# First stage of a four-block kernel: batch 2's queries ahead of its Gram product, normalisers earlier and in one matmul, two key-sum buffers

## The edit

- `HEAD`: N follows KV for batch 1 and S for batch 2; batch 2's four Q products, S and N come before its Gram product and KV.
- S has a key-sum buffer for each batch, and GpSimd no longer waits for the other batch's S.
- N's rows hold the sums twice, so that the reciprocal's high and low part stand in different partitions of one tile (`rec2`), and BC is one matmul instead of two.
- KV computes only the two 64x64 blocks of a head pair that are used, in half-width matmuls on two column groups, instead of 128x128 products that VectorE then masked.
- The input comes in four loads with a semaphore each; the first key weights are split before the first normalisation, their low part by VectorE, and the high part of the normalised input by ScalarE.
- GpSimd makes the constant tables after the first key sum, not before the first block; `pick` takes eight selects instead of four.
- SyncE's small loads follow the loop over the slices.

```diff
         q = [at(f"q{b}", [P, CH, SL], F32, l0) for b in range(B)]
         q_hi = [at(f"q_hi{b}", [P, CH, SL], F32R, l0) for b in range(B)]
         q_lo = [at(f"q_lo{b}", [P, CH, SL], F32R, l0) for b in range(B)]
-        in_kv = [l0[0]]
         kv = [at(f"kv{b}", [P, CH, P], F32, l0) for b in range(B)]
-        pick = at("pick", [P, CH, P], F32, in_kv)
         kvo_hi = [at(f"kvo_hi{b}", [P, CH, D], F32R, l0) for b in range(B)]
+        in_kvo = [l0[0]]
+        pick = at("pick", [P, CH, P], F32, in_kvo)
         kvo_lo = [at(f"kvo_lo{b}", [P, CH, D], F32R, l0) for b in range(B)]
-        ksum = at("ksum", [P, SL], F32, in_xn)
+        ksum = [at(f"ksum{b}", [P, SL], F32, w) for b, w in enumerate((in_xn, l0))]
         ksum_t = at("ksum_t", [P, 2, SL], F32, l0)
 
         nk = [at(f"nk{b}", [P, CH * 34], F32, in_xn) for b in range(B)]
         rec = at("rec", [P, P], F32, in_xn)
-        rec_hi = [at(f"rec_hi{b}", [P, SL], F32R, w) for b, w in enumerate((in_xn, l0))]
-        rec_lo = [at(f"rec_lo{b}", [P, SL], F32R, w) for b, w in enumerate((in_xn, l0))]
+        rec_hi = at("rec_hi", [P, P], F32R, in_xn)
+        rec_sgn = at("rec_sgn", [P, P], F32, in_xn)
+        rec2 = [at(f"rec2_{b}", [P, SL], F32R, w) for b, w in enumerate((in_xn, l0))]
 
 
         me = [here[0]]
...
 
 
         HEAD = [("Q", 0, j) for j in range(2, CH)] + [("G", 0, c) for c in range(KC)] + [("S", 0, 0)]
-        HEAD += [("KV", 0, 0)] + [("G", 1, c) for c in range(KC)] + [("N", 0, 0)]
-        HEAD += [("Q", 1, 0), ("Q", 1, 1), ("S", 1, 0), ("Q", 1, 2), ("Q", 1, 3), ("KV", 1, 0), ("N", 1, 0)]
+        HEAD += [("KV", 0, 0), ("N", 0, 0)] + [("Q", 1, j) for j in range(CH)] + [("S", 1, 0), ("N", 1, 0)]
+        HEAD += [("G", 1, c) for c in range(KC)] + [("KV", 1, 0)]
         TAIL = [("BC", 0, 0), ("KVO", 0, 0), ("K+", 0, 0), ("BC", 0, 1), ("KVO", 0, 1), ("K+", 0, 1), ("BC", 0, 2),
                 ("KVO", 1, 0), ("OUT", 0, 0), ("K+", 0, 2), ("BC", 0, 3), ("KVO", 1, 1), ("OUT", 0, 1), ("K+", 0, 3),
                 ("BC", 1, 0), ("OUT", 0, 2), ("K+", 1, 0), ("BC", 1, 1), ("OUT", 0, 3), ("K+", 1, 1),
...
 
         def sync_program(sp):
             xv = a["L0_attn_hidden_states"].rearrange("b (t p) d -> p (b t) d", p=P)
-            for half in range(2):
-                load(sp, x[:, half * TB:(half + 1) * TB, :], xv[:, half * TB:(half + 1) * TB, :], x_loaded)
+            for i in range(NT // 2):
+                load(sp, x[:, 2 * i:2 * i + 2, :], xv[:, 2 * i:2 * i + 2, :], x_loaded[i])
             cols = {n: a[f"L0_attn_W{n}"].rearrange("(c p) n -> p c n", p=P) for n in "kqv"}
             rows = a["L0_attn_Wo"].rearrange("(j p) n -> p j n", p=P)
             stage = {"k": wk_f, "q": wq_f, "v": wv_f, "o": wo_f}
...
                 if s:
                     sp.wait_ge(product, made(s - 1, ("KVO", 1, 1)))
                 load(sp, stage["o"][:], rows[:, s * CH:(s + 1) * CH, :], w_loaded["o"])
-                if s == 1:
-                    small_loads(sp)
+            small_loads(sp)
             for p in range(1, BLOCKS):
                 if p != 2:
                     sp_moe(sp, p // 2)
...
                             pattern=[[-1, P]], channel_multiplier=1).then_inc(consts, 1)
             for half in range(2):
                 pool_rstd(pool, 0, 0, half)
-            weight_lo("k", 0)
             weight_lo("q", 0)
-
+            pool_l0(pool, link, weight_lo)
+            for p in range(1, BLOCKS):
+
+                norms = [(1, p - 1, 0), (1, p - 1, 1), (0, p, 0), (0, p, 1)]
+                for of, block_, half in norms if p != 3 else [norms[i] for i in (0, 2, 1, 3)]:
+                    pool_rstd(pool, of, block_, half)
+                if p == 2:
+                    pool_l1_loop(pool, link)
+                if p != 2:
+                    pool_moe(pool, p // 2)
+            for half in range(2):
+                pool_rstd(pool, 1, BLOCKS - 1, half)
+
+        def tables(pool, link):
+
+            g = nc.gpsimd
             link(g.memset(below[:], 1.0))
             g.affine_select(out=below[:], in_=below[:], compare_op=ALU.is_gt, fill=0.0, base=0,
                             pattern=[[1, P]], channel_multiplier=-1).then_inc(consts, 1)
 
             link(g.memset(pick[:], 0.0))
-            for t in range(TB):
-                ins = g.affine_select(out=pick[:], in_=pick[:], compare_op=ALU.not_equal, fill=1.0, base=-32 * t,
-                                      pattern=[[-2, CH], [-1, 2], [0, P // 2]], channel_multiplier=1)
-                if t < TB - 1:
-                    link(ins)
+            for row0 in range(0, P, 32):
+                for part in range(2):
+                    ins = g.affine_select(out=pick[:], in_=pick[:], compare_op=ALU.not_equal, fill=1.0,
+                                          base=-row0 - NORMS * part,
+                                          pattern=[[-2, CH], [-1, 2], [0, P // 2]], channel_multiplier=1)
+                    if (row0, part) != (P - 32, 1):
+                        link(ins)
             ins.then_inc(consts, 1)
 
             link(g.memset(up_to[:], 1.0))
...
             g.memset(onesb[:], 1.0).then_inc(consts, 1)
             for l in range(2):
                 g.memset(router[l][:], 0.0).then_inc(consts, 1)
-            pool_l0(pool, link, weight_lo)
-            for p in range(1, BLOCKS):
-
-                norms = [(1, p - 1, 0), (1, p - 1, 1), (0, p, 0), (0, p, 1)]
-                for of, block_, half in norms if p != 3 else [norms[i] for i in (0, 2, 1, 3)]:
-                    pool_rstd(pool, of, block_, half)
-                if p == 2:
-                    pool_l1_loop(pool, link)
-                if p != 2:
-                    pool_moe(pool, p // 2)
-            for half in range(2):
-                pool_rstd(pool, 1, BLOCKS - 1, half)
 
         def pool_rstd(pool, of, p, half):
 
...
                 g.tensor_tensor(xn_lo[:, sl], xn[:, sl], xn_hi[:, sl].bitcast(F32), ALU.subtract).then_inc(split_lo, 1)
             pool.wait_ge(split_lo, 2)
             for b in range(B):
-                for zero in (nk[b], rec_hi[b], rec_lo[b]):
+                for zero in (nk[b], rec2[b], kv[b]):
                     g.memset(zero[:].bitcast(F32), 0.0).then_inc(rec_zeroed, 1)
             for s in range(NS):
                 for b in range(B):
 
                     pool.wait_ge(dve_done, dve_through(s, ("K", b, TB - 1)))
                     hi, lo = k_hi[b][:].bitcast(F32), k_lo[b][:].bitcast(F32)
+                    if s:
+                        pool.wait_ge(product, made(s - 1, ("S", b, 0)))
                     if s or b:
-                        pool.wait_ge(product, made(s, ("S", 0, 0)) if b else made(s - 1, ("S", 1, 0)))
+                        pool.wait_ge(ksum_ready, s * B + b)
                     link(g.tensor_tensor(ksum_t[:], hi[:, 0:2], hi[:, 2:4], ALU.add))
-                    link(g.tensor_tensor(rest_of(lo)[0], lo[:, 0], lo[:, 1], ALU.add))
+                    link(g.tensor_tensor(ksum[b][:], lo[:, 0], lo[:, 1], ALU.add))
                     link(g.tensor_tensor(ksum_t[:, 1], ksum_t[:, 0], ksum_t[:, 1], ALU.add))
                     link(g.tensor_tensor(ksum_t[:, 0], lo[:, 2], lo[:, 3], ALU.add))
-                    link(g.tensor_tensor(ksum_t[:, 0], ksum_t[:, 0], ksum[:], ALU.add))
-                    g.tensor_tensor(ksum[:], ksum_t[:, 0], ksum_t[:, 1], ALU.add).then_inc(ksum_ready, 1)
+                    link(g.tensor_tensor(ksum_t[:, 0], ksum_t[:, 0], ksum[b][:], ALU.add))
+                    g.tensor_tensor(ksum[b][:], ksum_t[:, 0], ksum_t[:, 1], ALU.add).then_inc(ksum_ready, 1)
+                    if (s, b) == (0, 0):
+                        tables(pool, link)
                 if s + 1 < NS:
                     weight_lo("k", s + 1)
                     weight_lo("q", s + 1)
-
-        def rest_of(_):
-            return [ksum[:]]
 
         def pool_moe(pool, l):
             g = nc.gpsimd
...
                 for j in range(2):
                     v.memset(same_head[i * HC:(i + 1) * HC, j * HC:(j + 1) * HC], float(i == j)).then_inc(const_casts, 1)
 
-            def stats(src, half, make=None, y_before=0):
+            def stats(src, half, make=None, y_before=0, loaded=None):
 
                 of = int(src is y)
                 tiles = range(half * TB, (half + 1) * TB)
...
 
 
             for half in range(2):
-                dve.wait_ge(x_loaded, 32)
-                stats(x, half)
+                stats(x, half, loaded=x_loaded)
+            dve.wait_ge(w_hi_ready["k"], 1)
+            v.tensor_tensor(wk_lo[:], wk_f[:], wk_hi[:].bitcast(F32), ALU.subtract).then_inc(w_lo_ready["k"], 1)
             for i in range(4):
                 turn_lo(i)
-            for half in range(2):
-                dve.wait_ge(xn_ready, (half + 1) * TB)
-                sl = slice(half * TB, (half + 1) * TB)
-                v.tensor_copy(xn_hi[:, sl], xn[:, sl]).then_inc(split_hi, 1)
             dve_l0(dve, link, mark, settle)
```

(58 more changed lines are left out.)

## The program it belongs to

```python
q = relu(x @ Wq);  k = relu(x @ Wk);  v = x @ Wv          # per head, (b, h, s, 64)
kv = einsum('bhsd,bhse->bhde', k, v)
qkv = einsum('bhsd,bhde->bhse', q, kv)
key_sum = k.sum(axis=2)
normalizer = clip(einsum('bhsd,bhd->bhs', q, key_sum), 1e-06, None)[..., None]
out = (qkv / normalizer) reshaped to (b, s, 2048) @ Wo + bo
```

## The kernel as it stood

| | us |
|---|---|
| median of 3 runs (lowest to highest) | 738.49 (737.87 to 738.69) |
| the profiled execution's own time | 735.94 |
| its span in the trace | 734.2 |
| TensorE matmul busy (share of the span) | 621.0 (85%) |
| VectorE busy | 400.7 (55%) |
| ScalarE busy | 333.6 (45%) |
| GpSimd busy | 207.9 (28%) |

### Profiler output for the unedited kernel

How to read it: one execution, slowest core, us unless ns; L and a number is a source line. 1 busy time by engine, 2 the same in 40 slices (tenths; PEclk the granted TensorE clock), 3 DMA queues, 4 the chain that set the end, 5 groups by cost and what they waited for, 6 DMA issues and landing times.

```text
span 734.2 us, 11176 instructions
## 1 busy us (share of the span) xinstructions
PE 621.0 (85%) x4068; PEld 408.8 (56%) x4068; DVE 400.7 (55%) x904; ACT 333.6 (45%) x666; POOL 207.9 (28%) x304
## 2 busy tenths in 40 slices
PE   3999958999999986699972899999999999489990
PEld 1877846788878876356641444444444445246650
DVE  3426600662374158532227788988989855442235
ACT  5413302343233121623312549898898884622321
POOL 3981503341614401161342121311101100141331
PEclk9999988999999999599995789999999999799995
DMA  5100790020020001931413000000000000841213
GB/s 176 54 1 29 150 130 38 29 87 1 5 97 1 1 1 47 298 115 36 114 59 97 0 1 1 3 1 2 2 1 2 1 2 1 271 146 56 90 48 121
DMA packets 40741, 42.53 MB, mean 58 GB/s; under 512 B 7600, under 2 KB 36144, under 8 KB 40688
## 3 DMA queue, kind: packets, MB, share of 16 engines
q1 hardware_dynamic: 38480, 35.77, 17.6%
q0 software_dynamic: 2208, 6.04, 2.3%
HBM read 30.77 MB, written 11.03 MB: 57 GB/s over the span
## 4 chain that ended last, share of the span: by engine, by line
PE 65%; DVE 11%; POOL 6%; ACT 6%; DMA 5%; SPq 3%; issue 3%; ACTq 0%; POOLq 0%; DVEq 0%
PE psum L1335 8%; PE psum L1365 8%; PE psum L1061 7%; PE psum L289 6%; PE psum L291 6%; PE psum L290 6%; PE psum L1092 4%; PE psum L1319 4%; SPq L330 3%; ACT pr L1232 2%; DVE stat L610 2%; PE psum L996 2%; POOL sorted_x L565 2%; PE psum L1291 2%; PE psum L917 1%
## 5 line engine op out<-in xcount | busy, mean ns | idle before, releaser
L1457 DVE TENSOR_REDUCE mx<-psum 128x1 f32<-128x512 f32 x256 | 158.9, 683 | 18.4 <-PE psum L1335 17.7
L1232 ACT ACTIVATE pr<-psum 128x512 f32<-128x512 f32 x256 | 138.9, 599 | 25.5 <-PE psum L1350 24.9
L1335 PE MATMUL psum<-kT,qT 32*128 32x512 f32 x256 | 81.5, 512 | 3.2 <-DVE mx L1457 1.9
L1365 PE MATMUL psum<-pr,vals 128*32 128x256 f32 x1024 | 77.9, 389 | 0.0
L1350 PE MATMUL psum<-qT,kT 32*128 32x512 f32 x256 | 65.9, 492 | 0.2 <-DVE qkv L1439 0.2
L1335 PEld LDWEIGHTS psum<-kT,qT 32*128 32x128 f32 x256 | 35.4, 188 | 50.3 <-issue 23.4
L889 ACT ACTIVATE sg<-psum 128x256 f32<-128x256 f32 x46 | 17.6, 383 | 96.9 <-PE psum L1061 62.6
L787 DVE TENSOR_TENSOR h<-sg,psum 128x256 f32<-128x256 f32 x46 | 19.3, 421 | 72.9 <-ACT sg L889 72.9
L917 PE MATMUL psum<-ident,xn_id 128*128 128x128 f32 x64 | 15.7, 406 | 50.4 <-ACT xn_id L830 50.2
L1061 PE MATMUL psum<-w_gu,xgT 128*128 x120 | 56.4, 592 | 0.0
L571 POOL DMA_INDIRECT routed_y<-yr,xg x30 | 28.8, 959 | 84.0 <-DVE yr L795 84.0
(11 more groups left out here) (198 smaller groups left out, 1401.5 us busy)
## 6 DMA issues: line engine op xcount, KB each, us to landing
w_gu<-in_L_ffn_gate_w SPq DMA_DIRECT2D x16, 256.0 KB, 5.8
w_gu<-in_L_ffn_up_w SPq DMA_DIRECT2D x16, 256.0 KB, 5.9
w_d<-in_L_ffn_down_w SPq DMA_DIRECT2D x16, 256.0 KB, 5.8
xg<-sorted_x SPq DMA_DIRECT2D x30, 128.5 KB, 2.1
sorted_x<-zeros SPq DMA_DIRECT2D x30, 128.0 KB, 6.1
wk_f<-in_L_attn_Wk SPq DMA_DIRECT2D x4, 512.0 KB, 5.8
wq_f<-in_L_attn_Wq SPq DMA_DIRECT2D x4, 512.0 KB, 6.6
wv_f<-in_L_attn_Wv SPq DMA_DIRECT2D x4, 512.0 KB, 3.6
```

Source lines behind the costliest of these rows:

```text
L1232: nc.scalar.activation(pr[d % 3][:, j], s2_bank(d, j), ACT.Exp, scale=SCALE).then_inc(exp_ready, 1)
L1335: mm(s1_bank(c, j), qT1[n % 2][rows, t * P:(t + 1) * P], kT[n // GH][rows, :], start=True, stop=True).then_inc(s1_made, 1)
L1365: last = mm(ps[AV_BANK][j * VW:(j + 1) * VW, cols], vals[:, n // NKV * TB + kc, n % NKV // GH * GH + j, :], pr[d % 3][:, j, cols], start=( ...
L1457: v.tensor_reduce(mx[n % 2][:, t, j:j + 1], s1_bank(c, j), AX.X, ALU.max, negate=True).then_inc(max_read, 1)
```

## A guess before measuring

TensorE was taken to bound the kernel, busy 18.3 of 20 us in a slice's worst stretch. The terms 13.5 + 5.5 + 4.5 + 7 - 2 gave 28.5 us gained: 710 us, range 700 to 723.

## On the chip

Run time went down by 3.2%.

| | before | after |
|---|---|---|
| median, us (lowest to highest) | 738.25 (737.87 to 738.69) | 714.86 (712.44 to 716.61) |
| ratio to before, 95% interval | | 0.968 (0.965 to 0.971) |
| profiled execution's own time, us | 735.94 | 715.23 |
| its span, us | 734.2 | 713.5 |

The change saves 23.4 us by the medians, 20.7 us between the two profiled executions.

A forecast was written before the change was run, and what follows sets the result against it.

The forecast's parts named there:

- The hole: TensorE's 12.24 us idle before 113.38, behind slice 2's key weights, closes; with the slow matmuls after it, 13.5 us gained.
- One matmul less in each BC: Each BC loses its second matmul, 0.23 us; 24 lie in slices paced by TensorE: 5.5 us gained.
- KV in half-width matmuls: 32 half-length records on two column groups overlap; 0.75 us for each of six later KV, 4.5 us gained.
- the other outcome that the forecast named: Half-width KV matmuls do not overlap, 14 us more, and slice 0 drags 20 us: about 746 us, slower at chance 0.03.
- The earlier normalisers: Reciprocal chain leaves the front of the first BC: 1.74 us idle in slices 1 and 2, twice that in the last: 7 us.
- twice the idle time: In the last slice, where no next slice fills in, the gain was estimated at twice 1.74 us.
- Slice 0: Second key sum near 60 us, wanted near 51; set against the normaliser chain no longer waited for, 2 us lost.

## Looking back

### Why the forecast came near: the hole, BC and KV as forecast, two other terms too favourable

The forecast was 710 us, a gain of 28.5; the kernel takes 714.86 us (before 738.25), a gain of 23.4. It came near because its largest term and two more held, and not because errors cancelled: the two terms that missed were both too favourable. More than half of the gain has one cause. In the kernel before, SyncE issued 24 us of small loads, 30 blocks of zeros among them, ahead of the key weights of slice 2; ScalarE then stood behind that load, and TensorE idle behind ScalarE for 12.24 us. **With those loads moved behind the loop and nothing else changed, the kernel before took 724.71 us against 740.01 beside it, 12.7 to 17.2 us less.**

- **The hole: forecast 13.5 us, measured 14.9 us** by the moved loads alone. This step was right. The trace of the kernel before gives 13.9: from the first OUT of a slice's tail to the next slice's S it takes 48.1 us in slice 0 and 34.3 in slice 1. That is 12.24 us of idle time and the matmuls behind it that started 0.43 us apart instead of 0.23.
- **One matmul less in each BC: forecast 5.5 us, measured 4.9.** With every BC matmul issued twice, the changed kernel slowed from a ratio of 0.968 to 0.975, and its slices from 57.82 to 59.60 us, 1.78 us for eight. Right.
- **KV in half-width matmuls: forecast 4.5 us, in line with the trace.** KV fell from 1.91 and 1.78 us to 1.08 and 1.15, about 1.5 us for each slice's two. The two column groups overlap; the other outcome that the forecast named, half-width matmuls that each pay a full issue, did not come about. The Trainium skill, "TensorE: Matmul & The Clock Gate", Part 3, says that matmuls on different tiles of the array, column tiles among them, run concurrently; this trace agrees, with 32 half-length records in 1.08 us. This term was not run by itself.
- **The earlier normalisers: forecast 7 us, mis-sized as a saving of idle time.** The forecast took the whole 1.74 us of a slice's idle time as gone. It became 1.15, since the new order brings two waits of its own: 0.38 us for VectorE's two `nk` copies between S and N, and 0.78 us for ScalarE's copy of the Gram product, which now stands directly ahead of KV. By idle time the term is thus about 0.6 us in each of slices 1 and 2, not 1.74. The last slice gained 4.1 us in all, where KV and twice the idle time had promised 5.
- **Yet the new order is not small.** With the old order and everything else as changed, the kernel took 722.28 us, by the ratios 5.8 us more, and a slice 61.10 us instead of 57.82. The reciprocal chain on VectorE (3.9 us) again stood ahead of the first BC's q; TensorE waited 2.53 us, and its next matmuls ran at the 1.2 GHz level for about 4 us (granted clock 0.89 over 15 us). So with shorter BC and KV but the old order, 1.0 of the 4.3 us per slice would have been had. The parts do not add up one by one.
- **Slice 0: forecast 2 us lost, measured 7.7, the step that failed most.** Without the hole, the way from slice 0's S to slice 1's takes 63.8 us before and 69.7 after; that is 5.9 us more, although eight shorter BC give 1.8 back there. The wait itself was foreseen (second key sum near 60 us, wanted near 51; in the trace 59.4 and 50.9). What was mis-sized is what the forecast set against it, the normaliser chain that slice 0 no longer waits for: a wait of 9 us was to come down to a loss of 2. In the trace before that chain cost slice 0 at most two waits of 1.01 and 0.74 us and 1.6 us for the half-pace matmuls behind them, 3.3 us in all, and the shorter KV gives 1.5 more. The other side was larger than counted too: after 8.66 us of idle time S, N and the first part of the Gram product ran at half pace (S 2.05 us instead of 0.89, N 1.94 instead of 1.01), which cost 2.2 us, and three short waits of 0.38, 0.78 and 0.61 us follow. So 12.6 us stand against 4.8.
- **What the tables cost.** With the constant tables made after the second key sum instead of before it, the wait of 8.66 us fell to 0.30, and the changed kernel took 705.62 us, by the ratios 9.7 us less than it did. The rest of the change was thus worth some 33 us, and nearly a third of that went back into the place of 8.7 us of GpSimd work that nobody needed before 60 us.

In sum, by stretches of the two traces, forecast first and measured second: the hole 13.5 and 13.9 us, slice 0 without it (the loss, and BC's gain of 1.8) -0.2 and -5.9, slices 1 and 2 5.1 and 4.3 each, the last slice 5.0 and 4.1. The 0.9 us gained up to the first S and the 0.9 us lost behind the first block had no term of their own. So of 28.5 us forecast 20.7 stand in the traces, and slice 0 makes up 5.7 of the 7.8 missing; by the medians the gain is 23.4.

The 0.9 us behind the first block, in code that the change does not touch, are no more than what executions differ by: this stretch takes between 450.0 and 452.4 us in the traces of the six kernels run. The first S comes at 40.6 to 41.9 us in the four traces with the earlier split of the weights and at 42.8 and 43.0 in the two without. What stays open is what KV's half-width form is worth when it is done alone, and how the gain at the start divides between the input in quarters and the work that moved between the engines; neither was tried.

### What to carry to other kernels

Read program order on the queues that nobody counts as busy: a DMA queue that issues work for a later stage ahead of the next tile's weights stops the engine that bounds the kernel, and a load that is not urgent belongs behind the last one that is. When work moves between engines or in time, list who needs each result first; constants needed at 60 us should not stand ahead of a sum needed at 51. And count a stall with the slow matmuls that follow it, and an order with the waits that it brings.

### What the runs showed of the hardware

A short wait can cost nearly as much again in clock. With the old order, TensorE was idle 1.79 us, busy 1.13 and idle 0.74 us, and the 512-column matmuls behind that started 0.42 us apart until about 137 us, then 0.23. The two paces answer to the two levels, 1.2 and 2.4 GHz. It does not always happen. The same place in the kernel before has 1.00 (in slice 0 1.01) and 0.74 us of idle time. Behind it the matmuls run 0.23 us apart in slices 1 and 2, but 0.43 us apart in slice 0, from 68.55 us to about 72; and with the small loads moved, slice 0 had the same two waits and its matmuls ran 0.23 us apart. So the length of these waits alone does not say which pace follows.

The Trainium skill, "TensorE: Matmul & The Clock Gate", Part 1, names half rate as the state after idleness. The slow matmuls behind the waits of 12.24 and of 8.66 us agree, and the pairs of short waits show that in this kernel it can also come after 1.01 and 0.74 us, or stay away.
